# A graph network in two layers: VectorE's longer operands in PSUM, node sums in two banks

## The chip, the cores and the metric

The kernel runs on one core of a Trainium2 chip. The metric is the device time of the whole program in microseconds (us). The median of three runs of the kernel before is 2301.03 us (2298.28 to 2304.08).

## What is computed

There are 6250 nodes with 256 float32 values each, and 106,250 directed edges sorted by destination, 17 per node on average, each with 64 attributes. Layer 0 takes for each node the mean of `x[src]` over its incoming edges, joins it to the node's own row, multiplies by a 512 x 256 matrix, adds the input, and normalizes the row. Layer 1 is graph attention with 8 heads of 32 values:

```
xp    = x1 @ W                                  # per node, 8 heads x 32
alpha = leaky_relu(a_src[src] + a_dst[dst] + a_edge, 0.2)      # per edge and head
ea    = exp(alpha - max over the edges of dst)
out[dst] = sum(xp[src] * ea) / (sum(ea) + 1e-16)
y = layernorm(x1 + out + bias) * gamma + beta
result = layernorm(x1 + y)
```

All of it is float32.

## The kernel before

The edges are cut into 831 tiles of 128, one edge per partition. Both layers run over the tiles in order. For each tile GpSimd issues one indirect DMA that fetches the rows of the 128 source nodes, one per partition (L256 in layer 0, from `x`; L751 in layer 1, from `xp_dram`, 264 values: 256 and `a_src` of the 8 heads). The indices are a column of `srcT` in SBUF. Apart from a few constants at the start nothing but these 831 issues stands in GpSimd's stream in either layer, and the wait in front of every fourth (layer 0) or fifth (layer 1) is for a free place in the ring of rows: 32 tiles in layer 0 (`SLOTS0`), 60 in layer 1 (`HELD`).

VectorE builds, for 4 or 5 tiles at once, a 0/1 matrix that says which node each edge belongs to, by comparing a counting row (`iota`) with the edges' node numbers (`relS`): `build_hot`, L561, in layer 0, `build_strip`, L887, in layer 1. TensorE multiplies it with the fetched rows and adds up in a PSUM bank per block of 128 nodes (L451, L845). Block c lives in `SUM[c % 3]`. It opens at the first tile that touches it and closes at the last; `OPENS` is 0, 12, 29, 46, ... and `CLOSES` 21, 38, 55, ..., 17 tiles apart, and a tile touches one or two blocks. A matmul of float32 shows as two instructions in the profile.

In layer 1, fetched rows have to be multiplied by their weights first: `weigh`, L897, on VectorE, for 5 tiles at once, in place, with 8 weights per row spread over 32 values each. The weights come out of a chain called a front, one for 15 tiles (56 in all), whose steps k = 0 to 12 stand between the matmuls of the 15 tiles before: the comparison for 32-node windows (`HOT`, L911), its turn on TensorE (L806) and copy on ScalarE (L855), the look-up of `a_dst` (L813), the sum of the logits (L916 `mixed`, L923, L927) for which the `a_src` of 16 fetched tiles are needed, up to 27 tiles ahead of the one whose matmuls stand there, the turn into `CHAIN` (L819), two scans for the maxima (L933, L935), an exchange of the edges between partitions (L824 to L827), the subtraction (L939 to L948), the exponential on ScalarE (L859), the turn back into `BACK` (L831), and a copy of the weights into the rows (L952, `WEIGHTS`). Then `weigh` takes them from the rows.

When a block closes, layer 0 does in order: `DRAIN` (L662 the count, its reciprocal, L506 the scaled copy on ScalarE), the product with the matrix, the norm (L669 to L680), and `TABLES` (L686, L687: the new row plus bias, and plus beta, stored for layer 1). In layer 1: `RATIO` (L979, L981, L983 the division of the sums; L987 the addition of the stored row; L989 to L993 the moments), `NORM1` (ScalarE, L867), `MIX1` (L1006 times gamma, L1009 plus the second stored row, moments), `NORM2` (L877) and the store. Each is put into the streams of its engines a fixed number of tiles behind the close. The order of each engine's work is thus written out by hand: a loop over tiles in each of the five streams, in which `due(t, lag)` tells which block's step stands at tile t. Engines wait for each other by semaphores and never change their order. TensorE waits before the opening of block c for `staged_ready` (layer 0) or `y1_made` (layer 1) of block c - 3, whose bank it takes, and in layer 0 two tiles after each close for that block's drain (L421).

The eight PSUM banks are `SUM` (3), and five others: `TE, AE, TURN, YB, WB` in layer 0 and `TR, LOOK, CHAIN, EDGE, BACK` in layer 1.

## Time and profile before

| | us |
|---|---|
| median of three runs | 2301.03 |
| the profiled execution | 2296.06 |
| its span, first to last instruction | 2294.2 |
| layer 0, first gather's start to last gather's end | 1050.5 |
| layer 1, the same | 1163.7 |
| after the last gather | 50.4 |

Names of engines in the profile: PE is TensorE's matmuls and PEld its weight loads, DVE is VectorE, ACT ScalarE, POOL GpSimd, SP the sync engine. `arena` is the large SBUF tensor out of which most tiles are cut, so most tiles carry its name; `bank` is PSUM. A row with `out<-in` names what is written and read, then shapes, count, busy time, mean length in ns, and after the second bar the engine's idle time in front of it and who ended it. "issue" means that the engine waited for nothing that the profile shows. The granted clock is that of TensorE, 1.00 being 2.4 GHz and 0.50 its other level, 1.2 GHz.

### The profile page before, as it was taken

The page shows a single profiled execution, that of the slowest core. Times are in us where ns is not written, and L with a number is a line of the kernel's source. Part 1 is how long each engine was busy: PE and PEld are TensorE (multiplying, and loading weights), DVE is VectorE, ACT ScalarE, POOL GpSimd, SP SyncE. Part 2 cuts the span into 40 slices and gives each one's busy share as a digit, 9 for nine tenths or more (in the row PEclk, how much of TensorE's full clock was granted, in tenths as well). Part 3 has the DMA queues.
Part 4 walks back from the last instruction along what each step waited for, and adds up shares of the span by engine and source line. Part 5 has one row for each costly group of instructions (what it writes and reads, how often), then busy time and mean ns, then how long its engine had stood idle before and what let it go on. Part 6 is the DMA issues. An engine that isn't in the chain of part 4 may idle for free.

```text
span 2294.2 us, 27465 instructions
## 1 busy us (share of the span) xinstructions
PE 1867.0 (81%) x8742; PEld 1525.2 (66%) x8742; DVE 944.3 (41%) x2460; ACT 480.4 (21%) x929; POOL 1709.8 (75%) x1677
## 2 busy tenths in 40 slices
PE   5999999998999999987477878777777877876875
PEld 4877777877877777875355656656665665665654
DVE  5221112121212111112266566656666656656665
ACT  1211211111221111211022222222222222122222
POOL 6777777777777777775777777777777777777770
PEclk9999999999999999998697888898798788789888
DMA  7565555555555555653444444444444444444441
GB/s 187 161 161 150 160 159 145 159 157 150 161 160 151 157 155 149 161 157 95 127 117 128 116 123 134 120 129 122 127 120 125 124 124 127 116 125 125 123 117 37
DMA packets 299640, 312.03 MB, mean 136 GB/s; under 512 B 190489, under 2 KB 246055, under 8 KB 299496
## 3 DMA queue, kind: packets, MB, share of 16 engines
q0 software_dynamic: 79776, 221.35, 35.5%
q1 hardware_dynamic: 218150, 87.19, 14.6%
q10 hardware_dynamic: 1570, 1.71, 0.3%
q8 instruction: 73, 1.20, 0.2%
q14 instruction: 71, 0.58, 0.1%
HBM read 282.60 MB, written 27.45 MB: 135 GB/s over the span
## 4 chain that ended last, share of the span: by engine, by line
POOL 24%; PE 11%; issue 8%; DVE 5%; DMA 4%; ACT 1%; DVEq 0%; POOLq 0%
POOL arena L751 24%; PE bank L845 9%; DMA arena<-xp_dram,srcT 4%; DVE arena L897 1%; PE bank L813 0%; DVE arena L923 0%; PE bank L819 0%; DVE arena L927 0%; ACT arena L867 0%; PE bank L825 0%; PE bank L826 0%; PE bank L827 0%; DVE arena L987 0%; DVE arena L989 0%; DVE arena L983 0%
## 5 line engine op out<-in xcount | busy, mean ns | idle before, releaser
L751 POOL DMA_INDIRECT arena<-xp_dram,srcT x831 | 910.7, 1096 | 271.4 <-issue 241.4
L256 POOL DMA_INDIRECT arena<-in_x,srcT x831 | 797.3, 959 | 261.4 <-issue 233.6
L845 PE MATMUL bank<-arena 128*128 128x264 f32 x2622 | 748.1, 438 | 42.8 <-DVE arena L897 42.5
L451 PE MATMUL bank<-arena 128*128 128x257 f32 x2622 | 672.0, 396 | 54.3 <-DMA arena<-in_x,srcT 51.9
L845 PEld LDWEIGHTS bank<-arena 128*128 128x128 f32 x2622 | 545.0, 218 | 147.7 <-issue 52.6
L451 PEld LDWEIGHTS bank<-arena 128*128 128x128 f32 x2622 | 486.8, 196 | 132.8 <-DMA arena<-in_x,srcT 70.7
L561 DVE TENSOR_TENSOR arena<-iota,relS 128x300 f32<-128x300 f32 x208 | 97.6, 471 | 520.2 <-PE bank L451 518.4
L897 DVE TENSOR_TENSOR arena<-arena 128x1280 f32<-128x1280 f32 x167 | 245.9, 1473 | 0.0
L819 PE MATMUL bank<-ident,arena 128*128 128x128 f32 x56 | 21.3, 381 | 141.8 <-DVE arena L927 141.7
L387 PEld LDWEIGHTS bank<-v_edge,arena 128*128 128x128 f32 x832 | 115.6, 201 | 6.9 <-ACT arena L496 0.7
L819 PEld LDWEIGHTS bank<-ident,arena 128*128 128x128 f32 x56 | 8.9, 159 | 162.8 <-DVE arena L927 162.3
L387 PE MATMUL bank<-v_edge,arena 128*128 128x16 f32 x832 | 105.7, 260 | 0.3 <-DVEq L616 0.3
L887 DVE TENSOR_TENSOR arena<-iota,relS 128x375 f32<-128x375 f32 x167 | 90.2, 541 | 15.3 <-PE bank L845 15.3
L496 ACT COPY arena<-bank 128x512 f32<-128x512 f32 x104 | 60.6, 583 | 140.9 <-PE bank L375 140.9
L488 ACT COPY arena<-bank 128x256 f32<-128x256 f32 x147 | 54.8, 373 | 163.0 <-PE bank L395 162.5
L806 PE MATMUL bank<-ident,arena 128*128 128x128 f32 x224 | 41.3, 316 | 51.8 <-DVE arena L911 51.8
L395 PE MATMUL bank<-ident,arena 128*128 128x128 f32 x294 | 63.0, 297 | 24.9 <-ACT arena L518 24.9
L813 PEld LDWEIGHTS bank<-arena 128*128 128x128 f32 x448 | 62.9, 208 | 26.4 <-ACT arena L855 19.4
L859 ACT ACTIVATE arena<-arena 128x128 f32<-128x128 f32 x56 | 17.3, 309 | 293.5 <-DVE arena L948 293.2
L923 DVE TENSOR_TENSOR arena<-arena 128x128 f32<-128x128 f32 (+2 forms) x70 | 17.5, 265 | 142.6 <-DMA arena<-xp_dram,srcT 141.3
L669 DVE BATCH_NORM_STATS2 arena<-bank 128x6 f32<-128x256 f32 x49 | 21.1, 432 | 132.2 <-PE bank L427 132.2
L395 PEld LDWEIGHTS bank<-ident,arena 128*128 128x128 f32 x294 | 35.1, 148 | 60.2 <-ACT arena L518 38.8
(145 smaller groups left out, 1654.2 us busy)
## 6 DMA issues: line engine op xcount, KB each, us to landing
arena<-in_edge_attr SPq DMA_DIRECT2D x51, 512.0 KB, 4.9
arena<-adst_dram SPq DMA_DIRECT2D x896, 1.0 KB
arena<-in_x,srcT POOLq DMA_INDIRECT x831, 2.8
arena<-xp_dram,srcT POOLq DMA_INDIRECT x831, 2.8
arena<-seg_dram SPq DMA_DIRECT2D x56, 192.0 KB
xp_dram<-arena SPq DMA_DIRECT2D x49, 132.0 KB
x_bias_dram<-arena SPq DMA_DIRECT2D x49, 128.0 KB, 2.0
x_beta_dram<-arena SPq DMA_DIRECT2D x49, 128.0 KB, 2.9
```

The costliest lines, as they stand in the source:

```text
L256: nc.gpsimd.indirect_dma_start(out=ring[:, r, t % BATCH, 0:D], out_offset=None, in_=x[:, :], in_offset=bass.IndirectOffsetOnAxis(ap=srcT[: ...
L387: last = nc.tensor.matmul(AE[:, 16 * q:16 * (q + 1)], edgeT[:, half, P * j:P * (j + 1)], v_edge[:, :], start=True, stop=True)
L395: last = nc.tensor.transpose(TURN[:, P * k:P * (k + 1)], source[:, P * k:P * (k + 1)], ident[:, :])
L451: last = nc.tensor.matmul(SUM[c % 3][:, 0:D + 1], strips[:, t % STRIPS, at:at + P], ring[:, r, t % BATCH, 0:D + 1], start=(t == OPENS[c]), ...
L488: nc.scalar.copy(target, TURN[:, 0:D]).then_inc(turned_copied, 1)
L496: nc.scalar.copy(edgeT[:, half, :], TE[:, :]).then_inc(te_copied, 1)
L561: nc.vector.tensor_tensor(strips[:, part, LEAD_IN:LEAD_IN + REACH], iota[:, 0:REACH].unsqueeze(1).to_broadcast([P, BATCH, REACH]), relS[:, ...
L751: nc.gpsimd.indirect_dma_start(out=rows[:, t % HELD, :], out_offset=None, in_=xp_dram[:, :], in_offset=bass.IndirectOffsetOnAxis(ap=srcT[: ...
L813: last = nc.tensor.matmul(LOOK[:, QUAD * HEADS * g:QUAD * HEADS * (g + 1)], hotT[:, P * g:P * (g + 1)], windows[:, p, g, :], start=True, s ...
L845: last = nc.tensor.matmul(SUM[c % 3][:, 0:XROW], strips1[:, t % SPAN_TILES, at:at + P], rows[:, t % HELD, :], start=(t == OPENS[c]), stop= ...
L887: nc.vector.tensor_tensor(strips1[:, at:at + n, LEAD_IN:LEAD_IN + REACH], iota[:, 0:REACH].unsqueeze(1).to_broadcast([P, n, REACH]), relS[ ...
L897: nc.vector.tensor_tensor(v, v, rows[:, at:at + n, D:XROW].unsqueeze(3).to_broadcast([P, n, HEADS, C]), ALU.mult).then_inc(weighted, 1)
```

## The change

The third bank of the sums becomes `CONST`: columns 0 to 127 hold a copy of the counting row, columns 128 to 383 a copy of the bias. The sums use the other two in turn, and the opening of block c waits for block c - 2. In layer 1, `EDGE` moves into the bank of `CHAIN`, the first sum of the logits (`MIXED`) into the bank of `LOOK`, and the bank so freed (`SCRATCH`) holds the divided sums (`RATIOS`) and the scaled row (`SCALED`), each once instead of twice. The weighing reads its weights where TensorE's turn has left them, in `BACK`; their copy into the rows (L952) stays, since the matmul sums them as well. Instructions of the changed lines keep their shapes and counts. Two copies are added, of the counting row and of the bias, once each.

```
-        SUM = PS[0:3]
+        SUM, CONST = PS[0:2], PS[2]
...
-                                wait(pe, staged_ready, c - 2)
+                                wait(pe, staged_ready, c - 1)
                             at = strip_at(t, c)
-                            last = nc.tensor.matmul(SUM[c % 3][:, 0:D + 1], ...
+                            last = nc.tensor.matmul(SUM[c % 2][:, 0:D + 1], ...
...
                 def build_hot(b):
-                                            iota[:, 0:REACH].unsqueeze(1).to_broadcast([P, BATCH, REACH]),
+                                            CONST[:, 0:REACH].unsqueeze(1).to_broadcast([P, BATCH, REACH]),
...
                 def make_weights():
                     dve.wait_ge(weights, 16 * 11)
+                    order.did(nc.vector.tensor_copy(CONST[:, P:P + D], bias_all))
...
                 dve.wait_ge(made, 3)
+                order.did(nc.vector.tensor_copy(CONST[:, 0:P], iota[:, :]))
+                order.settle()
...
-                        nc.vector.tensor_tensor(x1_bias[:, c % 2, :], x1_new[:, c % 2, :], bias_all, ALU.add)
+                        nc.vector.tensor_tensor(x1_bias[:, c % 2, :], x1_new[:, c % 2, :], CONST[:, P:P + D], ALU.add)
...
-        TR, LOOK, CHAIN, EDGE, BACK = PS[3:8]
+        TR, LOOK, CHAIN, BACK, SCRATCH = PS[3:8]
+        EDGE = CHAIN[:, P:P + 2]
+        MIXED = LOOK[:, P:2 * P]
+        RATIOS, SCALED = SCRATCH[:, 0:D], SCRATCH[:, D:2 * D]
...
                     if k == TURN_BACK:
                         pe.wait_ge(powers_ready, q + 1)
-                        wait(pe, weight_ready, q)
+                        wait(pe, weighted, SPAN_TILES // STEP * q)
                         nc.tensor.transpose(BACK[:, 0:P], powers, ident[:, :]).then_inc(weight_turned, 1)
...
-                            wait(pe, y1_made, c - 2)
+                            wait(pe, y1_made, c - 1)
...
                         act.wait_ge(norm1_ready, c + 1)
-                        nc.scalar.activation(t1[:, c % 2, :], y1[:, c % 2, :], ACT.Identity, bias=nmr1[:, c % 2:c % 2 + 1],
+                        nc.scalar.activation(SCALED, y1[:, c % 2, :], ACT.Identity, bias=nmr1[:, c % 2:c % 2 + 1],
...
                 def build_strip(b):
-                                            iota[:, 0:REACH].unsqueeze(1).to_broadcast([P, n, REACH]),
+                                            CONST[:, 0:REACH].unsqueeze(1).to_broadcast([P, n, REACH]),
...
                 def weigh(b):
-                    dve.wait_ge(weight_ready, b // (SPAN_TILES // STEP) + 1)
+                    dve.wait_ge(weight_turned, b // (SPAN_TILES // STEP) + 1)
+                    first = HEADS * (STEP * b % SPAN_TILES)
+                    w = BACK[:, first:first + HEADS * n].rearrange("p (t h) -> p t h", h=HEADS)
                     v = rows[:, at:at + n, 0:D].rearrange("p t (h c) -> p t h c", c=C)
-                    nc.vector.tensor_tensor(v, v, rows[:, at:at + n, D:XROW].unsqueeze(3).to_broadcast([P, n, HEADS, C]),
+                    nc.vector.tensor_tensor(v, v, w.unsqueeze(3).to_broadcast([P, n, HEADS, C]),
                                             ALU.mult).then_inc(weighted, 1)
...
-                        nc.vector.tensor_tensor(hot, iota[:, 0:WINDOW].unsqueeze(1).to_broadcast([P, GROUP, WINDOW]),
+                        nc.vector.tensor_tensor(hot, CONST[:, 0:WINDOW].unsqueeze(1).to_broadcast([P, GROUP, WINDOW]),
...
-                        order.did(nc.vector.tensor_tensor(mixed, LOOK[:, 0:P], a_edge[:, HEADS * first:HEADS * (first + GROUP)], ALU.add))
+                        order.did(nc.vector.tensor_tensor(MIXED, LOOK[:, 0:P], a_edge[:, HEADS * first:HEADS * (first + GROUP)], ALU.add))
...
-                        nc.vector.tensor_tensor(y1[:, r, :].rearrange("p (h c) -> p h c", c=C), sums[:, 0:D].rearrange("p (h c) -> p h c", c=C),
+                        nc.vector.tensor_tensor(RATIOS.rearrange("p (h c) -> p h c", c=C), sums[:, 0:D].rearrange("p (h c) -> p h c", c=C),
...
-                        order.did(nc.vector.tensor_tensor(y1[:, r, :], y1[:, r, :], x1_bias_in[:, r, :], ALU.add))
+                        order.did(nc.vector.tensor_tensor(y1[:, r, :], RATIOS, x1_bias_in[:, r, :], ALU.add))
...
-                        order.did(nc.vector.tensor_tensor(t1[:, r, :], t1[:, r, :], gamma_all[:, :], ALU.mult))
+                        order.did(nc.vector.tensor_tensor(SCALED, SCALED, gamma_all[:, :], ALU.mult))
                         order.settle()
                         wait(dve, result_made, c - 1)
-                        nc.vector.tensor_tensor(y2[:, r, :], t1[:, r, :], x1_beta_in[:, r, :], ALU.add).then_inc(y2_made, 1)
+                        nc.vector.tensor_tensor(y2[:, r, :], SCALED, x1_beta_in[:, r, :], ALU.add).then_inc(y2_made, 1)
```

L923 reads `MIXED` where it read `mixed`. Line numbers in this document are those of the kernel before, unless said otherwise.

## Rows read from the trace of the kernel before

**Rows 1.** The page: busy us of each engine, share of the span, instructions

```profile
PE 1867.0 (81%) x8742; PEld 1525.2 (66%) x8742; DVE 944.3 (41%) x2460; ACT 480.4 (21%) x929; POOL 1709.8 (75%) x1677
```

**Rows 2.** Busy us (count) PE, PEld, DVE, ACT, POOL; clock, DMA share, GB/s

```profile
11.50:1062.00 1050.50, 963.86 (x4833) 799.31 (x4833) 217.88 (x686) 206.39 (x498) 797.26 (x831) 0.97 0.58 156
1080.10:2243.80 1163.70, 864.16 (x3732) 695.81 (x3732) 689.51 (x1670) 257.66 (x400) 910.69 (x831) 0.84 0.47 124
```

**Rows 3.** Timeline: start us, length us, engine, line, what; two stretches

```profile
1508.13 1.47 DVE L897 TENSOR_TENSOR arena<-arena 128x1280 f32<-128x1280 f32 x1
1508.51 1.91 POOL L751 DMA_INDIRECT arena<-xp_dram,srcT  x1 [0.30 <-issue]
...
1516.90 0.54 DVE L887 TENSOR_TENSOR arena<-iota,relS 128x375 f32<-128x375 f32 x1
1517.05 1.21 POOL L751 DMA_INDIRECT arena<-xp_dram,srcT  x1 [0.30 <-PE bank L845]
```

**Rows 4.** The timeline in two other stretches

```profile
1221.11 0.17 DVE L979 TENSOR_SCALAR arena<-bank 128x8 f32<-128x8 f32 x1 [0.53 <-PE bank L845]
...
1221.55 0.42 DVE L983 TENSOR_TENSOR arena<-bank,arena 128x256 f32<-128x256 f32 x1
1221.71 0.95 POOL L751 DMA_INDIRECT arena<-xp_dram,srcT  x1 [0.31 <-issue]
...
1257.46 0.42 DVE L933 TENSOR_TENSOR_SCAN arena<-arena,bank 128x128 f32<-128x128 f32 x1 [0.30 <-PE bank L819]
1257.62 0.95 POOL L751 DMA_INDIRECT arena<-xp_dram,srcT  x1 [0.30 <-issue]
```

**Rows 5.** Groups by line: count, busy us, mean ns, idle us before by releaser

```profile
L751 POOL DMA_INDIRECT arena<-xp_dram,srcT x831 | 910.7, 1096 | 271.4 <-issue 241.4 <-POOLq L201 18.5 <-PE bank L845 11.6
```

**Rows 6.** One line each: lengths in ns min/median/max, first and last start

```profile
L751 POOL DMA_INDIRECT arena<-xp_dram,srcT x831: 942/946/2267, 1080.1 to 2242.8; - x167
...
L256 POOL DMA_INDIRECT arena<-in_x,srcT x831: 942/946/1827, 11.5 to 1060.7; - x167
```

**Rows 7.** Groups by line, VectorE's

```profile
L897 DVE TENSOR_TENSOR arena<-arena 128x1280 f32<-128x1280 f32 x167 | 245.9, 1473 | 0.0
...
L561 DVE TENSOR_TENSOR arena<-iota,relS 128x300 f32<-128x300 f32 x208 | 97.6, 471 | 520.2 <-PE bank L451 518.4 <-ACT relS L471 0.9
L887 DVE TENSOR_TENSOR arena<-iota,relS 128x375 f32<-128x375 f32 x167 | 90.2, 541 | 15.3 <-PE bank L845 15.3
...
L911 DVE TENSOR_TENSOR arena<-iota,relT 128x512 f32<-128x512 f32 x56 | 38.4, 685 | 0.0
...
L935 DVE TENSOR_TENSOR_SCAN arena<-arena 128x128 f32<-128x128 f32 x56 | 23.9, 427 | 1.9
...
L987 DVE TENSOR_TENSOR arena<-arena 128x256 f32<-128x256 f32 x49 | 21.0, 429 | 5.1
...
L983 DVE TENSOR_TENSOR arena<-bank,arena 128x256 f32<-128x256 f32 x49 | 20.8, 425 | 1.7
...
L944 DVE SCALAR_TENSOR_TENSOR arena<-arena 128x128 f32<-128x128 f32 x56 | 19.8, 354 | 2.0
```

**Rows 8.** Groups by line, ScalarE's

```profile
L867 ACT ACTIVATE arena<-arena 128x256 f32<-128x256 f32 x49 | 29.4, 600 | 69.6 <-DVE arena L1000 69.6
L518 ACT ACTIVATE arena<-bank,arena 128x256 f32<-128x256 f32 x49 | 27.6, 564 | 17.2 <-DVE arena L680 17.2
```

**Rows 9.** The timeline near layer 1's end, TensorE

```profile
2239.81 2.03 PE L845 MATMUL bank<-arena 128*128 128x264 f32 x8
```

**Rows 10.** Waits of VectorE, 1110 to 2240 us: us in total, times, longest

```profile
DVE arena L923 <- DMA arena<-xp_dram,srcT: 123.3, 46, 5.7
```

**Rows 11.** The timeline after the last gather, VectorE

```profile
2244.72 0.29 DVE L923 TENSOR_TENSOR arena<-arena 128x128 f32<-128x128 f32 x1 [4.42 <-DMA arena<-xp_dram,srcT]
...
2262.87 0.36 DVE L923 TENSOR_TENSOR arena<-arena 128x120 f32<-128x120 f32 x2
```

**Rows 12.** Busy us in the stretch between those two, columns as in rows 2

```profile
2245.00:2263.20 18.20, 13.71 (x64) 11.37 (x65) 13.25 (x35) 5.07 (x8) 0.00 (x0) 0.91 0.10 27
```

More of the change, by code:

```diff
@@ L447, in _ @@
                             if t == OPENS[c]:
-                                wait(pe, staged_ready, c - 2)
+                                wait(pe, staged_ready, c - 1)
                             at = strip_at(t, c)
-                            last = nc.tensor.matmul(SUM[c % 3][:, 0:D + 1], strips[:, t % STRIPS, at:at + P], ring[:, r, t % BATCH, 0:D + 1],
+                            last = nc.tensor.matmul(SUM[c % 2][:, 0:D + 1], strips[:, t % STRIPS, at:at + P], ring[:, r, t % BATCH, 0:D + 1],
                                                     start=(t == OPENS[c]), stop=(t == CLOSES[c]))
@@ L505, in _ @@
                         act.wait_ge(rdeg_made, c + 1)
-                        nc.scalar.activation(staged[:, c % 2, :], SUM[c % 3][:, 0:D], ACT.Copy, scale=rdeg[:, c % 2:c % 2 + 1]).then_inc(staged_ready, 1)
+                        nc.scalar.activation(staged[:, c % 2, :], SUM[c % 2][:, 0:D], ACT.Copy, scale=rdeg[:, c % 2:c % 2 + 1]).then_inc(staged_ready, 1)
                     c = due(t, TURN_AGG + 1)
@@ L661, in _ @@
                         dve.wait_ge(summed, CLOSES[c] + 1)
-                        order.did(nc.vector.tensor_scalar(rdeg[:, r], SUM[c % 3][:, D:D + 1], 1.0, None, ALU.max))
+                        order.did(nc.vector.tensor_scalar(rdeg[:, r], SUM[c % 2][:, D:D + 1], 1.0, None, ALU.max))
                         order.settle()
@@ L704, in gnn_kernel @@
         seg = carve(2, 3 * P)
-        mixed, summed_logits, logits = carve(P), carve(P), carve(P)
+        summed_logits, logits = carve(P), carve(P)
         scan_a = carve(2, P)
@@ L709, in gnn_kernel @@
         x1_bias_in, x1_beta_in = carve(2, D), carve(2, D)
-        y1, t1, y2, result = carve(2, D), carve(2, D), carve(2, D), carve(2, D)
+        y1, y2, result = carve(2, D), carve(2, D), carve(2, D)
         rden = carve(2, HEADS)
@@ L842, in _ @@
                         if t == OPENS[c]:
-                            wait(pe, y1_made, c - 2)
+                            wait(pe, y1_made, c - 1)
                         at = strip_at(t, c)
-                        last = nc.tensor.matmul(SUM[c % 3][:, 0:XROW], strips1[:, t % SPAN_TILES, at:at + P], rows[:, t % HELD, :],
+                        last = nc.tensor.matmul(SUM[c % 2][:, 0:XROW], strips1[:, t % SPAN_TILES, at:at + P], rows[:, t % HELD, :],
                                                 start=(t == OPENS[c]), stop=(t == CLOSES[c]))
@@ L923, in front @@
                                 order.did(nc.vector.tensor_tensor(summed_logits[:, HEADS * begin:HEADS * end].rearrange("p (t h) -> p t h", h=HEADS),
-                                                                  mixed[:, HEADS * begin:HEADS * end].rearrange("p (t h) -> p t h", h=HEADS),
+                                                                  MIXED[:, HEADS * begin:HEADS * end].rearrange("p (t h) -> p t h", h=HEADS),
                                                                   rows[:, row:row + end - begin, D:XROW], ALU.add))
@@ L976, in _ @@
                     if c is not None:
-                        r, sums = c % 2, SUM[c % 3]
+                        r, sums = c % 2, SUM[c % 2]
                         dve.wait_ge(summed, CLOSES[c] + 1)
```

## The prediction, made before the result was known

> **What bounds the kernel now.** I read the busy times first, then the busy time of each stage, then GpSimd's own instructions, and last what VectorE and TensorE wait for.
>
> The page puts TensorE at 81% busy and GpSimd at 75% [rows 1]; by that line TensorE would be the bound. The two stages say otherwise. In each, GpSimd issues 831 gathers. From the first one's start to the last one's end are 1050.5 us in layer 0 and 1163.7 us in layer 1, of which 797.26 and 910.69 are busy [rows 2]. Between two gathers lies a pause of 0.30 us whatever happens around it [rows 3, 4]: 830 x 0.305 = 253, and 797.3 + 253 = 1050.3; 910.7 + 253 = 1163.7. Nothing is left over. GpSimd never waits longer than that pause for anything in either stage: the 11.6 us that the trace puts down to TensorE in layer 1 [rows 5] are pauses of the same length. So the issue of gathers sets the pace of both stages from end to end; the others follow it.
>
> The median gather lasts 946 ns in both layers, and the shortest 942; the longest is 2267 ns in layer 1 [rows 6]. 831 x 0.946 = 786.1. Layer 1 spends 910.7 - 786.1 = 124.6 us above it, layer 0 spends 797.3 - 786.1 = 11.2 us. These 135.8 us are the prize.
>
> What lengthens a gather can be read by the microsecond [rows 3]. One starts at 1508.51 while the weighing of rows (L897) runs from 1508.13 to 1509.60; it ends at 1510.42, which is 0.82 after the weighing's end. One starts at 1517.05 inside the building of counting strips (L887, 1516.90 to 1517.44) and ends at 1518.26, again 0.82 after that one's end. An undisturbed gather lasts 0.95. So about 0.12 us after its start a gather needs something that VectorE holds until its instruction ends. Both instructions take two inputs from SBUF. Those with one of their inputs in a PSUM bank do not hold it [rows 4]: a gather starts at 1221.71 inside L983 (1221.55 to 1221.97), another at 1257.62 inside the scan L933 (1257.46 to 1257.88), both reach their critical moment inside, and both last 0.95. L983 has its bank operand first, L933 has it second, so either place will do.
>
> The Trainium skill, SBUF — State Buffer, section "Who interferes with whom", says that a `tensor_tensor` with two SBUF inputs contends with GpSimd's reads, but that descriptor generation was seen unhurt by it and needs the write interface (inferred there). By that the gathers could not be lengthened by L897 and the gain would be nothing; rows 3 show that they are, so here the measurement decides.
>
> **The change part by part.**
>
> *Operands in PSUM.* Weighing (L897), strips (L561, L887), windows (L911), bias (L686, L987), scaled rows (L1006, L1009) and the logits' second sum (L923) each lose one of two SBUF inputs. Kept with two: the scan L935, L941 and L944, L927, and L687 in layer 0. To share out the 124.6 us, take each instruction of length L as waiting to be met by a gather that comes every 1.25 us: the loss of one is L x L / 2.5, and for the weighing, longer than 1.25, L - 0.62 [rows 7]. Weighing 167 x 0.85 = 142; strips 167 x 0.117 = 19.6; windows 56 x 0.188 = 10.5; L987, L1006, L1009 147 x 0.074 = 10.9; L923 about 2. Kept: L935 56 x 0.073 = 4.1, L941 and L944, of one shape, 112 x 0.050 = 5.6, L927 about 1.9, together 11.6. The sum is 197 where 124.6 was lost, so the hold is somewhat shorter than the instruction; the shares stand. Kept is 11.6 / 197 = 6%, or 7 us; gone are 117 us. In layer 0: strips 208 x 0.089 = 18.5 and L686 3.5 go, L687 3.5 and the preparations (about 4) stay; 22 / 29.7 of 11.2 is 8 us. **Gone together: 125 us.** Bounds: the whole excess, 136, and nothing.
>
> *Length of the changed instructions.* Reading one operand from a bank costs VectorE nothing: L983 takes 425 ns and L987, the same size from SBUF, 429 [rows 7]. Writing to a bank, and a broadcast read from a bank, have no row. The nearest is ScalarE's, whose L518 with its input in a bank takes 564 and L867 600 ns [rows 8], so I bound each at 40 ns either way, and take 0. About 13 such instructions a front would be 0.5 us on VectorE, which is 60% busy in layer 1 (689.5 of 1163.7 [rows 2]). The Trainium skill, ScalarE: Activation LUTs, section "Step-by-step: what each stage is for", has VectorE closer to SBUF and ScalarE closer to PSUM; by that these would be longer rather than shorter, without a figure.
>
> *Two banks for the sums.* A block now opens only after the drain of the block two before it. By the plan block c closes at tile 17c + 21 and c + 2 opens at tile 17c + 29, so 7 whole tiles of two matmul instructions lie between. Eight of these take 2.03 us at the higher clock [rows 9], so the 14 take 3.6, while the drain (L979 to the end of L983) takes 0.86, from 1221.11 to 1221.97 [rows 4]. The wait is met 2.7 us early at the least, unless VectorE is more than that behind. Layer 0 has a stronger excuse: TensorE waits for the same drain already two tiles after the close (L421). Cost 0; if the cover were gone, under 1 us for each of 98 blocks. The opening wait would hold all later matmuls, and behind them the release of slots to GpSimd.
>
> *Other waits.* The weighing waits for the turned weights in their bank instead of their copy L952; the copy stays in front of it in VectorE's own order, so nothing moves. The turn of the next weights (L831) waits for three weighings; the matmul right behind it in TensorE's order needs the same weighing. Cost 0. Two copies (128 and 256 elements) are added once, ahead of work that waits for loads: 0.
>
> **Who is next.** With 7 of 124.6 us left, GpSimd's layer 1 is 1163.7 - 117 = 1047 us, or 18.9 us for a front of 15 tiles, where it is 21.0 now. What do VectorE and TensorE need for a front? VectorE waits 123.3 us at L923 for gathered rows between 1110 and 2240 [rows 10], that is 2.3 us of 21.0, so their own pace is 18.7 at the clock granted now, 0.84 on the mean [rows 2]. That is level with the new pace of GpSimd, and the risk of this change. Two things speak for them keeping up. When the last gather is out, a front runs without gather waits: from 2244.72 to 2262.87, 18.15 us [rows 11], at a granted clock of 0.91 [rows 12], a mixture of the two levels 2.4 and 1.2 GHz. And the mean clock was 0.97 in layer 0, where TensorE had fewer idle stretches [rows 2]; shorter waits at L923 take idle stretches away. Slow fronts are absorbed: GpSimd may be up to 60 tiles ahead, and L923 needs it 27 ahead, a reserve of some 30 tiles x 1.25 = 37 us. I allow 6 us for fronts in which the reserve or the tail is worse than now.
>
> **Sum.** The profiled execution took 2296.06 us (its span 2294.2 and 1.9 around it). 2296.1 - 125 + 6 = 2177. The median of the runs is 2301.03, 5 us above the profiled one; so 2182.
>
> **Rivals.**
>
> *Engines set the pace.* TensorE and VectorE don't follow: the clock stays at 0.84, waits for each other grow, and a front takes 19.5 us. For: their own 18.7 is too near 18.9, and both engines work in a fixed order, so that each waits for the other's odd moments. Against: rows 11. 55.4 fronts x 0.6 = +33: about 2215. GpSimd would then show waits for TensorE longer than 0.3 us.
>
> *PSUM frees nothing.* GpSimd is held by something that every long VectorE instruction takes, or the broadcast operand counts otherwise. Rows 4 speak against it. Then 2301, give or take 5. The skill's rule on descriptor generation, cited above, comes out here.
>
> *The weighing gets slower (the other side).* Its weights are read from a bank with an innermost step of 0, 32 times each. Should that run at half rate, L897 takes 2.8 instead of 1.47 us, 3 x 1.33 = 4.0 us more in a front, and as TensorE takes its matmuls only behind it, it lies in the engines' own pace: 18.7 + 4.0 = 22.7 against 21.0 now, 55.4 x 1.7 = +94, less 8 in layer 0: 2387. It decides from (21.0 - 18.7) / 3 = 0.77 us more for each weighing. For: no row shows such a read. Against: L933 and L983 run at the pace of SBUF ones.
>
> **Chances.** Forecast 0.65; engines set the pace 0.23; nothing freed 0.06; slower weighing 0.06, of which a milder half-way form still ends faster at times (0.01). A difference of 0.3%, 7 us, is what a measurement of this kernel can tell. Faster 0.89, same 0.05, slower 0.06. The range: down to 2162, where all of the 136 goes and the allowance isn't used (2165) and the clock gives a little; up to 2228, the engines at 19.7 us a front.
>
> **What would show it.** Gathers of layer 1 at a mean near 955 ns where they had 1096; of layer 0 near 949; none of them ending 0.82 us behind an L897. The wait at L923 down from 141 to about 20 us. The weighing still 1.47 us. No wait at the opening of a block. The prediction is wrong if the gathers' mean falls and GpSimd then waits for slots, or if it doesn't fall.

## The result, and the profile after

The changed kernel takes 2169.91 us, the median of four runs (2166.31 to 2175.57), against 2301.44 (2298.28 to 2304.08, four runs): a ratio of 0.9431, 95% interval 0.9407 to 0.9456. The forecast was 2182 in a range of 2162 to 2228. The profiled execution took 2175.57 us, its span 2172.8.

From the page of the changed kernel: the busy times, the granted clock in 40 slices, and the first line of the chain of work that ended last.

```profile
PE 1840.2 (85%) x8742; PEld 1511.9 (70%) x8742; DVE 943.3 (43%) x2462; ACT 479.0 (22%) x929; POOL 1578.5 (73%) x1677
...
PEclk9999999999999999999768888988878988888977
...
PE 28%; DVE 14%; issue 3%; POOL 3%; ACT 2%; DMA 0%; DVEq 0%; POOLq 0%
```

TensorE's share of the span rose from 81% to 85% [rows 1], with nothing added to its work: the span got shorter around it. The last line gives the engines' shares of that chain. In the page of before it was

```profile
POOL 24%; PE 11%; issue 8%; DVE 5%; DMA 4%; ACT 1%; DVEq 0%; POOLq 0%
```

so GpSimd's share fell from 24% to 3%, and TensorE's rose from 11% to 28%.

Busy time by stretch, with the columns of rows 2: layer 0 and layer 1 from the first gather's start to the last one's end, and what follows.

```profile
11.90:1053.80 1041.90, 964.43 (x4832) 800.25 (x4833) 218.03 (x687) 206.32 (x498) 788.96 (x831) 0.96 0.57 158
1072.20:2112.70 1040.50, 825.02 (x3695) 672.11 (x3696) 684.18 (x1664) 253.90 (x397) 787.59 (x831) 0.84 0.51 138
2112.70:2172.80 60.10, 37.61 (x160) 30.38 (x158) 32.03 (x87) 12.25 (x21) 0.00 (x0) 0.78 0.08 24
```

Layer 0 took 1050.5 us and takes 1041.9; layer 1 took 1163.7 and takes 1040.5 [rows 2]. What follows the last gather took 50.4 and takes 60.1. The start grew by 0.4 us and the passage between the layers, from 18.1 to 18.4, by 0.3. So -8.6 - 123.2 + 9.7 + 0.7 = -121.4, which is the change of the spans.

The groups of GpSimd, and of the lines of VectorE and ScalarE that the change touched; L757, L905, L893, L919, L873, L991 and L995 are the lines L751, L897, L887, L911, L867, L983 and L987 of before.

```profile
L256 POOL DMA_INDIRECT arena<-in_x,srcT x831 | 789.0, 949 | 261.8 <-issue 233.0 <-PE bank L451 19.8 <-ACT srcT L471 9.0
L757 POOL DMA_INDIRECT arena<-xp_dram,srcT x831 | 787.6, 948 | 271.4 <-issue 239.8 <-POOLq L201 18.5 <-PE bank L851 13.1
...
L905 DVE TENSOR_TENSOR arena<-arena,bank 128x1280 f32<-128x1280 f32 x167 | 244.7, 1465 | 0.0
...
L561 DVE TENSOR_TENSOR arena<-bank,relS 128x300 f32<-128x300 f32 x208 | 97.1, 468 | 516.8 <-PE bank L451 515.3 <-ACT relS L471 0.5
L893 DVE TENSOR_TENSOR arena<-bank,relS 128x375 f32<-128x375 f32 x167 | 89.9, 539 | 17.7 <-PE bank L851 17.1 <-issue 0.3
...
L919 DVE TENSOR_TENSOR arena<-bank,relT 128x512 f32<-128x512 f32 x56 | 38.2, 682 | 0.0
...
L873 ACT ACTIVATE bank<-arena 128x256 f32<-128x256 f32 x49 | 27.7, 566 | 59.4 <-DVE arena L1008 58.3 <-issue 1.0
...
L991 DVE TENSOR_TENSOR bank<-bank,arena 128x256 f32<-128x256 f32 x49 | 21.2, 432 | 1.7
...
L995 DVE TENSOR_TENSOR arena<-bank,arena 128x256 f32<-128x256 f32 x49 | 20.8, 425 | 5.1
```

A gather of layer 1 now lasts 948 ns on the mean where it lasted 1096 [rows 5], 1.5 us in all above 831 times the median of 946. The longest is 1126 ns, where it was 2267 [rows 6]:

```profile
L757 POOL DMA_INDIRECT arena<-xp_dram,srcT x831: 942/946/1126, 1072.2 to 2111.7; - x167
```

One stretch of the timeline shows the same meeting as rows 3, a gather that starts 0.38 us into a weighing, at this length of 0.95 instead of 1.91:

```profile
1603.04 1.48 DVE L905 TENSOR_TENSOR arena<-arena,bank 128x1280 f32<-128x1280 f32 x1
1603.42 0.95 POOL L757 DMA_INDIRECT arena<-xp_dram,srcT  x1 [0.30 <-issue]
```

### The profile page after: what moved, and what is told of

Its sections match the earlier page's. It is cut to its first block, busy times and chain, and to the rows that moved or that the text cites. A ratio compares the mean times of both kernels' runs of the same rounds, so it can differ in the third digit from the quotient of the medians.

```text
span 2172.8 us, 27467 instructions
## 1 busy us (share of the span) xinstructions
PE 1840.2 (85%) x8742; PEld 1511.9 (70%) x8742; DVE 943.3 (43%) x2462; ACT 479.0 (22%) x929; POOL 1578.5 (73%) x1677
## 4 chain that ended last, share of the span: by engine, by line
PE 28%; DVE 14%; issue 3%; POOL 3%; ACT 2%; DMA 0%; DVEq 0%; POOLq 0%
PE bank L851 23%; DVE arena L905 3%; POOL arena L757 3%; PE bank L819 2%; PE bank L812 1%; DVE arena L893 1%; DVE bank L991 1%; DVE arena L997 1%; DVE arena L995 1%; ACT L865 1%; DVE arena L1019 1%; DVE arena L1017 1%; DVE bank L1014 1%; ACT bank L873 1%; DVE arena L919 1%
## 5 line engine op out<-in xcount | busy, mean ns | idle before, releaser
L757 POOL DMA_INDIRECT arena<-xp_dram,srcT x831 | 787.6, 948 | 271.4 <-issue 239.8
L256 POOL DMA_INDIRECT arena<-in_x,srcT x831 | 789.0, 949 | 261.8 <-issue 233.0
L851 PE MATMUL bank<-arena 128*128 128x264 f32 x2622 | 733.1, 432 | 40.5 <-DVE arena L905 40.5
L451 PE MATMUL bank<-arena 128*128 128x257 f32 x2622 | 671.3, 395 | 48.6 <-DMA arena<-in_x,srcT 46.9
L851 PEld LDWEIGHTS bank<-arena 128*128 128x128 f32 x2622 | 537.5, 215 | 143.1 <-issue 48.5
L451 PEld LDWEIGHTS bank<-arena 128*128 128x128 f32 x2622 | 487.2, 196 | 126.0 <-DMA arena<-in_x,srcT 62.8
L561 DVE TENSOR_TENSOR arena<-bank,relS 128x300 f32<-128x300 f32 x208 | 97.1, 468 | 516.8 <-PE bank L451 515.3
L905 DVE TENSOR_TENSOR arena<-arena,bank 128x1280 f32<-128x1280 f32 x167 | 244.7, 1465 | 0.0
L893 DVE TENSOR_TENSOR arena<-bank,relS 128x375 f32<-128x375 f32 x167 | 89.9, 539 | 17.7 <-PE bank L851 17.1
L496 ACT COPY arena<-bank 128x512 f32<-128x512 f32 x104 | 60.6, 583 | 136.9 <-PE bank L375 136.9
L812 PE MATMUL bank<-ident,arena 128*128 128x128 f32 x224 | 42.0, 319 | 51.1 <-DVE arena L919 51.1
L395 PE MATMUL bank<-ident,arena 128*128 128x128 f32 x294 | 62.9, 297 | 23.7 <-ACT arena L518 23.6
L861 ACT COPY arena<-bank 128x512 f32<-128x512 f32 x56 | 32.5, 581 | 202.3 <-PE bank L812 195.6
L812 PEld LDWEIGHTS bank<-ident,arena 128*128 128x128 f32 x224 | 31.4, 163 | 65.1 <-DVE arena L919 60.2
L395 PEld LDWEIGHTS bank<-ident,arena 128*128 128x128 f32 x294 | 35.1, 148 | 59.3 <-ACT arena L518 37.4
L819 PE MATMUL bank<-arena 128*128 128x32 f32 x448 | 63.0, 288 | 14.5 <-ACT arena L861 8.6
```

Source lines behind the costliest of these rows:

```text
L256: nc.gpsimd.indirect_dma_start(out=ring[:, r, t % BATCH, 0:D], out_offset=None, in_=x[:, :], in_offset=bass.IndirectOffsetOnAxis(ap=srcT[: ...
L395: last = nc.tensor.transpose(TURN[:, P * k:P * (k + 1)], source[:, P * k:P * (k + 1)], ident[:, :])
L451: last = nc.tensor.matmul(SUM[c % 2][:, 0:D + 1], strips[:, t % STRIPS, at:at + P], ring[:, r, t % BATCH, 0:D + 1], start=(t == OPENS[c]), ...
L561: nc.vector.tensor_tensor(strips[:, part, LEAD_IN:LEAD_IN + REACH], CONST[:, 0:REACH].unsqueeze(1).to_broadcast([P, BATCH, REACH]), relS[: ...
L757: nc.gpsimd.indirect_dma_start(out=rows[:, t % HELD, :], out_offset=None, in_=xp_dram[:, :], in_offset=bass.IndirectOffsetOnAxis(ap=srcT[: ...
L812: last = nc.tensor.transpose(TR[:, P * g:P * (g + 1)], hot[:, QUAD * g:QUAD * (g + 1), :].rearrange("p t w -> p (t w)"), ident[:, :])
```

## The experiments

The first question was whether gathers are held by VectorE instructions with two SBUF inputs, as rows 3 and 4 had it, and by nothing else; the second, what part of the gain belongs to which edit; the third, who sets the pace of layer 1 now. The expectations call it the lock theory that a VectorE instruction with two SBUF inputs holds a gather that comes to its critical moment inside it. By matching they mean that each lengthened gather of a trace is put down to the instruction whose end lies 0.82 us before the gather's own end.

### Parts of the change

**The weighing alone.** The kernel before, with the weighing's operand and the two waits that go with it:

```
-                        wait(pe, weight_ready, q)
+                        wait(pe, weighted, SPAN_TILES // STEP * q)
...
-                    dve.wait_ge(weight_ready, b // (SPAN_TILES // STEP) + 1)
+                    dve.wait_ge(weight_turned, b // (SPAN_TILES // STEP) + 1)
...
-                    nc.vector.tensor_tensor(v, v, rows[:, at:at + n, D:XROW].unsqueeze(3)...
+                    nc.vector.tensor_tensor(v, v, w.unsqueeze(3)...
```

> The kernel before, with only the weighing (L897) reading its weights from the bank; everything else stays in SBUF, sums in three banks. Lock theory, as the prediction shared the loss out by lengths: 142 of 197 of the 124.6 us, so about 90 us faster, 2211. Lock theory, as each lengthened gather of the kernel before is matched with the instruction that ends 0.82 us before its end: 161 gathers with L897, together 111 us, so about 2190, and the mean gather of layer 1 near 963 ns. Rival (the gain comes from the sum of all moved operands, or from the two banks): under 60 us.

Measured: 2194.78 us, ratio 0.955 (0.9531 to 0.9569). The groups of the gathers:

```profile
L751 POOL DMA_INDIRECT arena<-xp_dram,srcT x831 | 803.6, 967 | 271.6 <-issue 237.9 <-POOLq L201 18.7 <-PE bank L845 14.9
L256 POOL DMA_INDIRECT arena<-in_x,srcT x831 | 797.1, 959 | 261.1 <-issue 234.0 <-PE bank L451 18.9 <-ACT srcT L471 8.2
```

Layer 1's gathers are busy 803.6 us instead of 910.7, so the weighing alone brings 107 us; layer 0's stay at 797. By the medians it is 103 us. The matching (111) came near, the sharing by lengths (90) was too low.

**All but the weighing.** The changed kernel with the same three places put back.

> The changed kernel with the weighing put back: it reads its weights from the copied columns of the rows in SBUF. By shares of length: 35 us faster than before, 2266. By matching: 8 us in layer 0 and 12 in layer 1, so 20 us faster, 2281, with a mean gather of layer 1 near 1080 ns. Rival (each moved operand counts alike): half of the whole gain, 2235.

Measured: 2290.64 us, ratio 0.9966 (0.9952 to 0.998): 7 us of gain where both theories expected more.

```profile
L757 POOL DMA_INDIRECT arena<-xp_dram,srcT x831 | 907.4, 1092 | 271.5 <-issue 241.0 <-POOLq L201 18.6 <-PE bank L851 11.9
L256 POOL DMA_INDIRECT arena<-in_x,srcT x831 | 789.2, 950 | 261.2 <-issue 237.1 <-PE bank L451 15.9 <-ACT srcT L471 8.3
```

Layer 0 has its full gain (789.2). In layer 1 only 3.3 us of 910.7 went, though the instructions freed here had cost 12 to 14 by matching. Matching the gathers of this trace as before gives 161 held to the end of a weighing, for 120 us together instead of 111. That the shorter holds had gone is not shown to be the cause: the trace of the next kernel, in which none of them is gone, has 161 for 119 us too. Why the same number of meetings costs 111 us in one execution and 119 in another stays open.

The parts, 107 and 3 us of layer 1, are less than the whole, 123; by the medians of the whole program it is 103 and 7 against 131.5, which is beyond the intervals. One link between the two kinds of hold does stand in the traces. The windows (L911, 0.68 us) start within 0.2 us of a weighing's end in 36 fronts. Before, they held 4 gathers, for 1.4 us; with the weighing freed and nothing else they hold 21, for 5.2 us. A gather that the weighing holds ends 0.82 us behind it, and the critical moment of the next one comes 0.30 + 0.13 us later still, when the windows are over. So an instruction beside a longer one costs more once the longer one is freed, and what one edit brings depends on whether the other is there.

**Two banks alone.** The kernel before with `SUM[c % 2]` at its five places and the two waits at the opening for one block more.

> The kernel before with its sums in two banks in turn and nothing else. The drain is done 5.7 us before a block opens at the least in the kernel before, so no change: 2301, within 0.3%. Rival: a wait at the openings, up to 1 us for each of 98: 2301 to 2400 with waits at L451 or L845 for the drain.

Measured: 2300.4 us, ratio 1.0007 (0.9988 to 1.0026). No wait of TensorE for a drain at L451 or L845 stands in its trace. The two banks cost nothing that can be measured (the interval is -3 to +6 us).

### What holds a gather

Three kernels add one instruction at every fourth tile of layer 0 to the changed kernel, where VectorE has time and nothing depends on the result:

```
+                    if t % BATCH == 3 and 12 < t < USED:
+                        order.settle()
+                        order.did(...)
```

with, in turn, `tensor_tensor(diff, dprev, iota[:, 0:P]...to_broadcast([P, CHUNKS, P]), ALU.mult)`, the same with `CONST[:, 0:P]`, and `tensor_copy(diff, dprev)`. Each was run twice; the two runs lie within 2 us of each other, for the copy within 6.

**Two SBUF inputs.**

> The changed kernel with one more VectorE instruction at every fourth tile of layer 0 (205 of them): 128x896, both inputs in SBUF, its result unused. VectorE is 21% busy there, so its own 1.1 us each are hidden. Lock theory: a gather that meets it is held to its end. With a hold 0.15 us shorter than the instruction, 0.94 x 0.94 / 2.5 = 0.35 us each, 72 us in all: 2242, and gathers of layer 0 at a mean of 1035 ns. With the whole length, 0.48 each: 2268. No lock: 2170.

Measured: 2240.25 us, ratio 0.9743 (0.9708 to 0.9778). Groups, and a meeting from the timeline:

```profile
L256 POOL DMA_INDIRECT arena<-in_x,srcT x831 | 854.3, 1028 | 261.1 <-issue 232.4 <-PE bank L451 20.4 <-ACT srcT L471 8.2
...
L658 DVE TENSOR_TENSOR arena<-arena,iota 128x896 f32<-128x896 f32 x204 | 221.0, 1083 | 0.0
```

```profile
53.90 1.07 DVE L658 TENSOR_TENSOR arena<-arena,iota 128x896 f32<-128x896 f32 x1
53.99 1.81 POOL L256 DMA_INDIRECT arena<-in_x,srcT  x1 [0.30 <-issue]
```

The gather that starts 0.09 us into the added instruction ends at 55.80, 0.83 behind its end at 54.97. In the whole trace 143 gathers end 0.82 us behind an added instruction, and together they are 66 us too long: 0.32 us for each of 204 instructions. By a hold h that would be h x h / 2.5, so h is 0.89 us of the 1.08, an estimate: the hold leaves out about 0.2 us of the instruction. The trace shows where. In 171 cases a gather's critical moment, 0.13 us after its start, falls inside an added instruction. The 27 that fall into its first 0.13 us are not lengthened, and the 144 from 0.16 us on all are. One of the 27, at 0.11:

```profile
714.39 0.95 POOL L256 DMA_INDIRECT arena<-in_x,srcT  x1 [0.30 <-issue]
714.41 1.10 DVE L658 TENSOR_TENSOR arena<-arena,iota 128x896 f32<-128x896 f32 x1
```

The weighings of before have the same edge: 18 gathers in the first 0.14 us go free, and the 161 behind it are held.

**One of the two in PSUM.**

> The same as the one before, shape and count too, but the second input (the counting row, broadcast) is read from its bank. Lock theory: 2170, gathers of layer 0 at 949 ns as without it. Rival (any long VectorE instruction holds GpSimd): as the one before.

Measured: 2170.77 us, ratio 0.9441 (0.9407 to 0.9474), the same as the changed kernel's.

```profile
L256 POOL DMA_INDIRECT arena<-in_x,srcT x831 | 790.2, 951 | 260.9 <-issue 235.5 <-PE bank L451 17.4 <-ACT srcT L471 8.0
...
L658 DVE TENSOR_TENSOR arena<-arena,bank 128x896 f32<-128x896 f32 x204 | 219.9, 1078 | 0.0
```

```profile
50.13 1.08 DVE L658 TENSOR_TENSOR arena<-arena,bank 128x896 f32<-128x896 f32 x1
50.83 0.95 POOL L256 DMA_INDIRECT arena<-in_x,srcT  x1 [0.30 <-issue]
```

The added instruction takes 1078 ns where it took 1083, and the gather that comes to its critical moment inside it lasts 0.95. 142 gathers come to it 0.16 us or more into an added instruction in this trace, and it lengthens none. This is the cleanest pair of the study: one operand's place, 70 us.

**A copy, with one input.**

> The same place and count, but a copy of 128x896 float32 from SBUF to SBUF, one input. The copies of this size took 0.62 to 0.67 us in layer 0 of the kernel before, 0.7 ns an element where two inputs take 1.2. If one input never holds GpSimd: 2170. If the faster copy takes both ways to SBUF, it holds gathers as the two inputs do, for 0.5 us: 0.5 x 0.5 / 2.5 = 0.10 each, 20 us in all: 2190, gathers of layer 0 at 974 ns.

Measured: 2198.47 us, ratio 0.9561 (0.9526 to 0.9597): 28 us over the changed kernel, where 20 were expected.

```profile
L256 POOL DMA_INDIRECT arena<-in_x,srcT x831 | 819.9, 987 | 261.0 <-issue 232.7 <-PE bank L451 20.1 <-ACT srcT L471 8.1
...
L658 DVE COPY arena<-arena 128x896 f32<-128x896 f32 x204 | 130.6, 640 | 0.0
```

```profile
52.06 1.17 POOL L256 DMA_INDIRECT arena<-in_x,srcT  x1 [0.30 <-issue]
...
52.51 0.61 DVE L658 COPY arena<-arena 128x896 f32<-128x896 f32 x1
...
62.23 0.62 DVE L658 COPY arena<-arena 128x896 f32<-128x896 f32 x1
...
62.37 1.30 POOL L256 DMA_INDIRECT arena<-in_x,srcT  x1 [0.30 <-issue]
```

The timeline shows two different meetings. The gather of 62.37 starts inside a copy and ends 0.82 us behind it, as with two inputs. The gather of 52.06 had started 0.45 us before its copy, and yet it is lengthened: it ends at 53.23, 0.11 us behind the copy's end at 53.12. So a gather has a second critical moment, some 0.12 us before its end. 72 gathers ended 0.82 behind a copy (21 us in all), 59 ended 0.12 behind one (9.5 us); with two inputs there was none of the second kind. That accounts for the 28 us.

The Trainium skill, SBUF — State Buffer, section "Who interferes with whom", says that a VectorE instruction with two SBUF inputs contends with a GpSimd instruction that reads SBUF and not with one that only writes it, and that a copy in a mode with two ports takes GpSimd's read and write interface together. If the first moment is a read (the gather's indices lie in SBUF) and the second a write, the counts agree with that; no run shows what the gather does at either moment. The same section infers that a `tensor_tensor` leaves the generation of descriptors alone. At the second moment the counts bear that out (0 held); taken for the whole gather it does not hold, since the same instruction held 143 at the first.

### Who sets the pace of layer 1 now

In the changed kernel VectorE waits for gathered rows only at the beginning, five times, against 48 times and 141.3 us before:

```profile
DVE arena L931 <- DMA arena<-xp_dram,srcT: 23.4, 5, 12.2
```

After that VectorE does not wait for rows any more: TensorE and VectorE are behind. From the sixth front's L931 to the last one's, in the timeline:

```profile
1195.35 0.29 DVE L931 TENSOR_TENSOR arena<-bank,arena 128x128 f32<-128x128 f32 x1
...
2139.94 0.35 DVE L931 TENSOR_TENSOR arena<-bank,arena 128x120 f32<-128x120 f32 x2
```

That is 944.6 us for 50 fronts, 18.9 each (18.8 in a second trace of the changed kernel); GpSimd needs 18.78 (1040.5 / 831 x 15). But GpSimd never waits longer than its pause either, since its reserve of places lasts to the end.

**Shorter gathers.** `rows[0:64, ...]` and `srcT[0:64, ...]` in the gather of layer 1. This leaves out half of the rows of each tile, so what it computes in layer 1 is not the result.

> The changed kernel; its gathers of layer 1 fetch the rows of 64 of the 128 edges of a tile, the other 64 partitions keep what lies there. If TensorE and VectorE now set the pace of layer 1 (VectorE waits for gathers only in the first fronts, and the layer ends 60 us after the last gather), shorter gathers bring nothing but the start: 2160 to 2170. If GpSimd still sets it (831 gathers at 1.25 us), the time falls with the gathers' length: at 0.6 us for a gather by 831 x 0.3 = 250 us less, down to whatever the others need.

Measured: 2167.84 us, ratio 0.9431 (0.941 to 0.9452), no different. The group, and the wait that was never over 0.3 us before:

```profile
L757 POOL DMA_INDIRECT arena<-xp_dram,srcT x831 | 749.0, 901 | 288.8 <-issue 238.3 <-PE bank L851 31.9 <-POOLq L201 18.7
```

```profile
POOL arena L757 <- PE bank L851: 31.9, 49, 3.5
```

A gather of half the rows lasts 901 ns, 47 less and not 350, so this was a weaker test than intended: 39 us of GpSimd's time. None of it reached the end. GpSimd now waits up to 3.5 us for a place, its last gather ends 22 us earlier (2090.6), and what follows takes 76 us instead of 60. So the other three engines, each in its fixed order, keep a pace close to 18.8 us a front of their own (18.9 by the fronts of this trace).

**One wait less, twice.** Two kernels each took away a part of TensorE's waits in the changed kernel: the windows two tiles earlier on VectorE,

```
-                    if k == HOT:
+                    if (q == 0 and k == HOT) or (k == WEIGH + 1 and q + 1 < FRONTS):
```

> The changed kernel; VectorE builds the windows of a front (L911) two tiles earlier in its order, right behind the first weighing. TensorE waits 51 us for it in all, in 20 of 56 fronts. If TensorE and VectorE set the pace, up to 50 us of waits go, but GpSimd's 18.77 us a front is only 0.1 below the 18.88 measured, so 5 to 15 us are left to win: 2155 to 2165, with more waits at L923. If GpSimd sets it, nothing: 2170. If the weighings get late by it: 2170 to 2180.

Measured: 2172.76 us, ratio 0.9449 (0.9427 to 0.9472). The wait at the turn of the windows fell from 51 to 20 us, and the one at the look-up, behind ScalarE's copy, rose from 9 to 31. And the exponential one tile earlier on ScalarE (`POWERS` 8 instead of 9):

> The changed kernel; the exponential of a front stands one tile earlier in ScalarE's order, in front of block steps that fell between. Engines' order sets the pace: part of the 48.6 us at the turn back (L837) goes, 2162 to 2168. Other waits take its place: 2170 to 2175.

Measured: 2170.31 us, ratio 0.9429 (0.9404 to 0.9454). The wait at L837 fell from 49 to 38 us, and the one at L851 for the weighing rose from 41 to 49. The changed kernel beside it:

> The changed kernel once more, beside the two before it, for differences of a few us: 2170, give or take 4.

It took 2168.2 us (0.9433, 0.9403 to 0.9463). Neither move brought anything: what one wait lost, another gained in large part.

**The table loads.** Once the first fronts are over, the longest single wait of TensorE looks like this in the timeline of the changed kernel:

```profile
1620.35 0.29 DVE L956 TENSOR_TENSOR arena<-bank,arena 128x128 f32<-128x128 f32 x1
...
1620.93 0.57 ACT L873 ACTIVATE bank<-arena 128x256 f32<-128x256 f32 x1 [1.23 <-DVE arena L1008]
...
1621.52 1.28 ACT L865 ACT_TABLE_LOAD   x1
...
1622.82 0.31 ACT L865 ACTIVATE arena<-arena 128x128 f32<-128x128 f32 x1
...
1623.18 0.48 PE L837 MATMUL bank<-ident,arena 128*128 128x128 f32 x1 [5.07 <-ACT arena L865]
```

The difference for the exponential is ready at 1620.64. ScalarE's order has the scaled row of a block in front (L873), then a table must be loaded because a square root had been taken before, and the exponential runs at 1622.82. TensorE has stood for 5.07 us by then. The next kernel replaces both square roots of a block (the first is shown; VectorE's reciprocal behind each goes):

```
-                        nc.scalar.activation(sd1[...], var1[...], ACT.Sqrt).then_inc(sd1_ready, 1)
+                        nc.scalar.activation(sd1[...], var1[...], ACT.Ln).then_inc(ln_made, 1)
+                        act.wait_ge(ln_made, 2 * c + 1)
+                        nc.scalar.activation(rsd1[...], sd1[...], ACT.Exp, scale=-0.5).then_inc(sd1_ready, 1)
```

> The changed kernel; in layer 1 ScalarE takes the inverse root as exp(-0.5 ln v) instead of a square root, and VectorE's reciprocal behind it goes (98 of 157 to 163 ns). If both functions come from one table, the 110 table loads of 1.28 us in layer 1 go. In the changed kernel TensorE waits 48.6 us in 17 fronts for the exponential, up to 5.1 us each, since a load and another block's step stand in front of it. If the engines' order sets the pace of layer 1: most of these waits go, their own pace falls below GpSimd's 18.77 us, VectorE waits for gathers (L931) in most fronts again, and the tail behind the last gather shrinks from 60 to 50: 2158 to 2163. If GpSimd sets it already: 2170, no change. If each change of function loads a table: slower, by up to 98 x 2.6 = 250 us of ScalarE, 2180 to 2300.

Measured: 2213.84 us, ratio 0.9624 (0.9598 to 0.9649). Each change of function loaded a table, 197 in layer 1 instead of 110; two of the four places:

```profile
L869 ACT ACT_TABLE_LOAD x49 | 62.9, 1283 | 0.9
...
L882 ACT ACT_TABLE_LOAD x49 | 62.9, 1283 | 0.9
```

That is the expectation's last case, in the lower part of its range: 87 loads more, 112 us of ScalarE, while the time rose by 44 to 46. It says how tight layer 1 is: ScalarE was 24% busy there and still counts. The Trainium skill, ScalarE: Activation LUTs, section "Table sets: the hidden batching unit", has one table with both functions; the loads placed automatically did not choose it. The last kernel loads that table by hand once, where layer 1 begins.

> The changed kernel with the inverse roots of layer 1 as exp(-0.5 ln v), as in the run that loaded a table at each change of function, but with one table that holds both functions, loaded once where layer 1 begins. The 110 table loads of layer 1 (1.28 us each, 141 us of ScalarE in the changed kernel) go, and 98 reciprocals of VectorE. If the fixed order of TensorE, VectorE and ScalarE sets the pace of layer 1 (18.8 us a front against GpSimd's 18.77): most of the 49 us that TensorE waits at the turn back (L837) go, their own pace falls below GpSimd's, VectorE waits for gathered rows in most fronts again, and the tail behind the last gather falls from 55 to 60 us to about 48: 2155 to 2163. If GpSimd's gathers set the time already: 2170, no change.

Measured: 2167.11 us, ratio 0.9435 (0.941 to 0.9459), 1.1 us from the changed kernel: no gain. Its stretches (layer 1 and what follows) and its wait for gathered rows:

```profile
1071.30:2111.70 1040.40, 825.88 (x3729) 670.28 (x3730) 672.24 (x1578) 138.06 (x386) 787.38 (x831) 0.87 0.52 138
2111.70:2165.00 53.30, 29.80 (x127) 23.59 (x125) 27.17 (x74) 7.14 (x21) 0.00 (x0) 0.78 0.09 28
```

```profile
DVE arena L937 <- DMA arena<-xp_dram,srcT: 51.2, 24, 12.4
```

ScalarE's busy time in layer 1 fell from 253.9 to 138.1 us, VectorE waits for gathers in 24 places again, and what follows is down from 60.1 to 53.3 us in the profiled execution (55.0 in the changed kernel's second profile). Only a part of the expected mechanism came: of the 49 us at the turn back 13 went, not most, and the wait of the turn into `CHAIN` for the logits rose from 47 to 62, so some of the time went to the next wait once more. The gain did not come at all. VectorE is held up by GpSimd again, whose 831 gathers take 1040 us as before. The two sides were level, as the prediction had it; taking time from one side alone brought nothing, in this run as in the one with the shorter gathers. No run took time from both at once.

No version that clearly beats the changed kernel was found.

## Why the prediction was right, and where it missed

*GpSimd sets the pace, and its excess is the prize.* Right. 131.4 us of gather time went, the two layers' stretches fell by 131.8, and the spans of the profiled executions by 121.4; the tail, the start and the passage took the 10.4 between. (The medians fell by 131.5; on that below.)

*Gone 125 us.* The term was mis-sized by 7: 117 + 8 were forecast, 123.2 + 8.6 were measured. What was kept with two inputs was put at 7 us in layer 1; the trace of the changed kernel has 1.5. The step that failed is "the hold is somewhat shorter than the instruction; the shares stand". A hold that begins 0.15 us or more into the instruction, as the added instruction showed, takes little from a weighing of 1.47 us and most from a scan of 0.43 or an L944 of 0.35: at 0.2 us short, 0.23 x 0.23 / 2.5 is 0.02 us, an estimate, where the prediction had 0.073. The same fault put the weighing's share at 90 us; alone it brought 107. And shares that are added up leave out that a long hold hides the shorter ones beside it, as the windows showed.

*Length of the changed instructions.* Right, inside the bounds. The weighing reads its weights from a bank, each 32 times, in 1465 ns instead of 1473; so the rival of the slower weighing was wrong. Writing to a bank costs VectorE 7 ns (L991 432 against 425 [rows 7]) and saves ScalarE 34 (L873 566 against 600 [rows 8]), which agrees with the Trainium skill, ScalarE: Activation LUTs, section "Step-by-step: what each stage is for", on the places of the two engines.

*Two banks cost nothing; the other waits neither.* Right. The first is shown by the kernel with the two banks alone. For the others there is the trace of the changed kernel: the weighing has no idle time in front of it (L905, 0.0), and the turn back at L837 waits for nothing but the exponential.

*Who is next.* Half right. The pace of both sides was called level, and it is: 18.9 (in the second trace 18.8) and 18.78 us. But the forecast had GpSimd in front, because the clock would rise with fewer waits. It hardly did: 0.84 in layer 1 in both of the executions compared. Over the other traces it is 0.83 in the two kernels whose weighing holds the gathers, and 0.84 or 0.85 in the second trace of the changed kernel and in the three with an instruction added in layer 0, so the rise is 0.01 to 0.02 and not the 0.91 of rows 12. The waits at L923 went, and TensorE's other waits stayed, up to 5.1 us at a time once the first fronts are over. So this part of the rival "engines set the pace" came true, without its price of 33 us, since fronts took 18.9 and not 19.5, and the reserve of places hid the rest. Its sign, waits of GpSimd over 0.3 us, did not show; it showed only with the shorter gathers. The wait of VectorE for gathers fell to the 20 us forecast, but as a sign it was misread: it means that VectorE comes late, not that GpSimd is in front.

*The allowance.* 6 us were given for fronts and tail; the tail took 9.7 more, the start and the passage 0.7.

*The sum.* For the profiled execution it was 2177 against 2175.6: 7 us too little gone, 4 too little allowed, 1 outside the span. The rest of the distance between 2182 and 2169.9 is the step from profile to median. Before, the median lay 5 us above the profiled execution and the prediction added that; after, it lies 5.7 below. Where one execution stands among its runs is chance, and was no term of the sum.

*"Nothing freed".* Wrong, by the pair of added instructions above all. The rule cited for it holds for one of a gather's two moments only. And the section cited has the other rule beside it, that two SBUF inputs contend with a GpSimd instruction that reads SBUF; by that one the gathers could be lengthened, and they were.

## What to carry to other kernels

Where GpSimd issues indirect DMAs back to back, compare their mean length with their median: the difference, times the count, is what VectorE takes from them. An operand in PSUM, for one of two inputs, gives it back at next to no cost to VectorE, and the longest instruction is worth more than its share of the time; a copy between SBUF tiles holds GpSimd too, at two moments. Before counting the whole prize, subtract the waits that the followers would lose from their own pace: where that comes out level with the new pace, shortening one side alone brings nothing, as it did here twice.

## What the runs showed beyond that

- A gather comes to a first critical moment 0.12 us after its start and to a second one 0.12 us before its end. The added instruction with two SBUF inputs met only the first (143 and 0 times), the copy both (72 and 59).
- The hold does not begin with the instruction: in its first 0.13 us no gather is held, from 0.16 on every one.
- The rows fetched hardly count in a gather's length on GpSimd: 128 rows 946 ns, 64 rows 899 (medians).
- Idle time on ScalarE is no proof that more work there is free: 112 us of added table loads cost about 45.
